# Storing each scale row four times, so that a scale transfer's outermost dimension is 16 rows in place of 4

**Profiler page.** One profiled execution on the slowest core, in us unless ns is written; L12 is line 12 of the kernel. 1 busy time (PEld: TensorE's weight loads), 2 busy tenths in 40 slices (PEclk: granted clock), 3 DMA queues, 4 the chain that ended last, 5 costly groups with the idle time before them and its releaser, 6 DMA issues.

```text
span 236.5 us, 4028 instructions; the slowest of 8 cores (225.6 to 236.5 us)
## 1 busy us (share of the span) xinstructions
PE 204.5 (86%) x1334; PEld 183.8 (78%) x1341; DVE 162.5 (69%) x301; ACT 136.8 (58%) x327; POOL 117.8 (50%) x108
## 2 busy tenths in 40 slices
PE   8686988389784999999999995999699999995992
PEld 5565676348674998898998974898599999995982
DVE  2454468527856248989779894588946879869594
ACT  2053367436564417489587774685476777683860
POOL 3122354455256146589576539518934315227571
PEclk9857799959999559999999998899999999999795
DMA  5844784332645142433604744162000000000002
GB/s 115 236 152 135 230 231 138 139 120 62 198 157 164 69 133 62 148 94 105 172 3 64 199 148 125 47 150 106 14 3 0 3 0 1 4 0 0 3 0 89
DMA packets 11852, 22.57 MB, mean 95 GB/s; under 512 B 1204, under 2 KB 1718, under 8 KB 11832
## 3 DMA queue, kind: packets, MB, share of 16 engines
q1 hardware_dynamic: 11832, 22.32, 32.2%
HBM read 21.79 MB, written 0.53 MB: 94 GB/s over the span
## 4 chain that ended last, share of the span: by engine, by line
PE 36%; DMA 22%; DVE 15%; POOL 10%; issue 7%; SPq 5%; ACT 4%; DVEq 0%; POOLq 0%; ACTq 0%
DMA s_stage<-wq_scales 10%; DMA s_stage<-wk_scales 9%; PE y_ps L948 5%; PE s_ps L913 5%; PE t_ps L922 4%; PE o_ps L934 4%; PE a_ps L874 4%; SPq L376 3%; POOL w_stage L440 3%; DMA s_stage<-wv_scales 3%; PE b_ps L874 2%; POOL prob L453 2%; PE a_ps L886 2%; PE b_ps L886 2%; PE y_ps L990 2%
## 5 line engine op out<-in xcount | busy, mean ns | idle before, releaser
L440 POOL TENSOR_TENSOR w_stage<-w_stage,s_stage 128x512 f32<-128x512 f32 x31 | 42.9, 1387 | 55.5 <-DMA s_stage<-wk_scales 21.1
L453 POOL TENSOR_TENSOR prob<-prob,row_inv 128x512 f32<-128x512 f32 x32 | 35.3, 1108 | 33.3 <-DVE row_inv L742 33.3
L561 ACT ACTIVATE prob<-s_ps,neg_max 128x256 f32<-128x256 f32 x64 | 29.6, 470 | 14.6 <-PE t_ps L922 9.9
L922 PE MATMUL t_ps<-ident,prob 128*128 128x128 f32 x128 | 21.1, 290 | 17.1 <-POOL prob L453 16.3
L745 DVE TENSOR_TENSOR pT_lo<-t_ps,pT_hi 128x512 fp32r<-128x512 f32 x32 | 21.9, 683 | 16.6 <-ACT pT_hi L567 16.5
L567 ACT ACTIVATE pT_hi<-t_ps 128x512 fp32r<-128x512 f32 x32 | 19.1, 597 | 23.5 <-PE t_ps L922 23.5
L922 PEld LDWEIGHTS t_ps<-ident,prob 128*128 128x128 f32 x128 | 15.3, 147 | 20.5 <-POOL prob L453 18.2
L737 DVE TENSOR_REDUCE neg_max<-s_ps 128x2 f32<-128x512 f32 x32 | 21.8, 682 | 3.4 <-PE s_ps L913 3.3
L913 PE MATMUL s_ps<-kT_hi,qT_hi 128*128 128x256 f32 x64 | 20.2, 316 | 0.5 <-DVE kT_lo L694 0.5
L750 DVE SCALAR_TENSOR_TENSOR oT_lo<-o_ps,bias,oT_hi 128x256 fp32r<-128x256 f32 x32 | 15.2, 476 | 6.9 <-ACT oT_hi L572 6.9
L572 ACT ACTIVATE oT_hi<-o_ps,bias 128x256 fp32r<-128x256 f32 x32 | 15.1, 472 | 6.8 <-PE o_ps L934 6.0
(11 more groups left out here) (183 smaller groups left out, 566.9 us busy)
## 6 DMA issues: line engine op xcount, KB each, us to landing
w_stage<-wq_codes SPq DMA_DIRECT2D x8, 256.0 KB
s_stage<-wq_scales SPq DMA_DIRECT2D x8, 256.0 KB
w_stage<-wk_codes SPq DMA_DIRECT2D x8, 256.0 KB
s_stage<-wk_scales SPq DMA_DIRECT2D x8, 256.0 KB
w_stage<-wv_codes SPq DMA_DIRECT2D x8, 256.0 KB
s_stage<-wv_scales SPq DMA_DIRECT2D x8, 256.0 KB
w_stage<-wo_codes SPq DMA_DIRECT2D x8, 256.0 KB
s_stage<-wo_scales SPq DMA_DIRECT2D x8, 256.0 KB
```

The source lines that it names most:

```text
L440: pool.tensor_tensor(w_stage[b][:, :], w_stage[b][:, :], s_stage[b][:, :], ALU.mult).then_inc(w_prod, 1)
L453: pool.tensor_tensor(prob[:, n % 2, :, :], prob[:, n % 2, :, :], row_inv[:, n % 2, :].unsqueeze(2).to_broadcast([P, QC, S]), ALU.mult).the ...
L561: e = act.activation(prob[:, n % 2, q, :], s_ps[n % 2][:, q * S:(q + 1) * S], ACT.Exp, bias=neg_max[:, n % 2, q:q + 1], accum_out=row_sum[ ...
L922: mm = pe.transpose(t_ps[:, k * S + q * P:k * S + (q + 1) * P], prob[:, n % 2, q, k * P:(k + 1) * P], ident[:, :])
```

**Old kernel.**

- time, median of 3 runs (lowest to highest): 238.28 us (234.55 to 239.47)
- the profiled execution's own time: 238.28 us
- its span, first to last instruction, on the slowest core: 236.5 us
- TensorE busy: 204.5 us (86%)
- VectorE / ScalarE / GpSimd busy: 162.5 / 136.8 / 117.8 us
- mean granted clock of TensorE on that core: 0.910
- share of DMA waits in the chain that ended last: 22%

**Computes.**

```python
def _mxfp4_matmul(x, codes, scales, block_size=32):
    w = codes * jnp.repeat(scales, block_size, axis=0)
    return x @ w

q = _mxfp4_matmul(x, wq_codes, wq_scales) + bq        # x: (B, 256, 256), wq: (256, 2048)
k = _mxfp4_matmul(x, wk_codes, wk_scales) + bk
v = _mxfp4_matmul(x, wv_codes, wv_scales) + bv
...
scores = jnp.einsum('bqhd,bkhd->bhqk', q, k) / jnp.sqrt(jnp.float32(HEAD_DIM))
attn = jax.nn.softmax(scores, axis=-1)
out = jnp.einsum('bhqk,bkhd->bqhd', attn, v).reshape(B, S, NUM_HEADS * HEAD_DIM)
return _mxfp4_matmul(out, wo_codes, wo_scales) + bo   # wo: (2048, 256)
```

**Change tried.** The host repeats every scale row four times, so a block's scales are 16 rows of 512 in DRAM (32 KB in place of 8 KB). The transfer reads each row 8 times in place of 32. The partitions receive the same values as before, 256 KB a transfer, by one instruction on the same queue. Codes, buffers, semaphores and the plan are as they were.

```diff
--- before.py
+++ after.py
@@ -29,6 +29,7 @@
 CORES = 8
 BLOCK = 32
 GROUP = 64
+QUEUES = 16
 LN_EPS = 1e-5
 RMS_EPS = float(np.finfo(np.float32).eps)
 BF16_1E8 = float(np.float32(1.0011717677116394e-08))
@@ -374,7 +375,7 @@
                 m, g = BLOCKS[i]
                 wait(sp, w_lo, i - NST + 1)
                 sp.dma_start(w_stage[i % NST][:, :], codes[m][g]).then_inc(w_in[i % NST], 16)
-                rows = scales[m][g].unsqueeze(1).to_broadcast([P // BLOCK, BLOCK, GW])
+                rows = scales[m][g].unsqueeze(1).to_broadcast([QUEUES, P // QUEUES, GW])
                 sp.dma_start(s_stage[i % NST][:, :], rows).then_inc(w_in[i % NST], 16)
 
             def load_tern(k):
@@ -1019,13 +1020,18 @@
         return np.ascontiguousarray(array.reshape(shape).transpose(order))
 
 
+    def each_queue(scale_rows):
+
+        return np.repeat(scale_rows, QUEUES * BLOCK // P, axis=1)
+
     shared = {}
     for m in "qkv":
         shared[f"w{m}_codes"] = rows(a[f"w{m}_codes"], DC, P, G, VG * HD, order=(2, 1, 0, 3)).reshape(G, P, GW)
-        shared[f"w{m}_scales"] = rows(a[f"w{m}_scales"], DC, P // BLOCK, G, VG * HD,
-                                      order=(2, 1, 0, 3)).reshape(G, P // BLOCK, GW)
+        shared[f"w{m}_scales"] = each_queue(rows(a[f"w{m}_scales"], DC, P // BLOCK, G, VG * HD,
+                                                 order=(2, 1, 0, 3)).reshape(G, P // BLOCK, GW))
     shared["wo_codes"] = rows(a["wo_codes"], G, VG, P, D, order=(0, 2, 1, 3)).reshape(G, P, GW)
-    shared["wo_scales"] = rows(a["wo_scales"], G, VG, P // BLOCK, D, order=(0, 2, 1, 3)).reshape(G, P // BLOCK, GW)
+    shared["wo_scales"] = each_queue(rows(a["wo_scales"], G, VG, P // BLOCK, D,
+                                          order=(0, 2, 1, 3)).reshape(G, P // BLOCK, GW))
     shared["biases"] = np.concatenate([rows(a[f"b{m}"], H, HD, order=(1, 0)) for m in "qkv"], axis=1)
     shared["bo"] = np.ascontiguousarray(a["bo"].reshape(1, D))
     shared["w_fc"] = rows(a["W_fc"].T, DC, P, HID // GW, GW, order=(0, 2, 1, 3)).reshape(TP // 2, P, GW)
```

**Effect.** Faster: a run takes 8.6% less time than it did.

| | before | after |
|---|---|---|
| time, median (lowest to highest), 12 runs each | 237.79 us (233.94 to 239.78) | 216.43 us (214.41 to 231.23) |
| ratio, with its 95% interval | | 0.914 [0.909, 0.920] |
| span of the profiled slowest core | 236.5 us | 215.0 us |
| mean granted clock of TensorE on it | 0.910 | 0.949 |

The change takes 8.6% off the kernel's time. The prediction was 212 us in a range of 202 to 224. In some of these runs the cores of one die had a lower clock (0.797 to 0.813 in the run of 231.23 us, where the other die had 0.951 to 0.973); the ratio leaves such runs out.

A forecast was written before the change was run, and what follows sets the result against it. Scale transfers on four DMA engines were taken to hold the kernel up to 177 us, with TensorE bounding the gain: 236.5 - 26 is 210.5, with time outside the span about 212 us, range 202 to 224.

The forecast's parts named there:

- Four engines read from the slices: Up to 177 us, slices at 62 to 69 GB/s, near four engines' 73, mean only four engines carry a scale transfer.
- The price of 3.6 us for 256 KB on four engines: Before the change, each scale transfer takes 3.6 us on four engines, and 32 of them 115 us.
- the 47 us of everything else: Four engines' share of the other 13.9 MB over 16 engines; with the scales, busy some 160 of 177 us.
- 0.9 us for a scale transfer, 76 us of DMA in all: With 16 rows all engines share: 0.9 us a scale transfer, about 76 us of DMA for the whole kernel.
- The long DMA waits leave the chain: Scale waits of 12 to 13 us in the chain go, as blocks land a few us after issue.
- A third of TensorE's bound withheld for VectorE and GpSimd: Of 39 us TensorE could save, 26 counted on, as VectorE (88% busy) and GpSimd become the next waits.
- The pace of 7.0 matmul records per us: TensorE's full-clock pace in the unstarved stretch; at it, 10 to 94 and 127.8 to 177.4 us take 54 and 40 us.
- The clock: TensorE's clock was 0.82 from 10 to 94 us; the forecast pace of 7.0 per us assumed full clock.
- What follows the weights stays: After 177.4 us there are no weights to wait for, so that part keeps its length.
- The way to the other side: Packets already spread over all engines, many small pieces slow: kernel stays about 237 us; chance of within 2%: 0.06.

**Why the prediction was right, and where its terms were off.**

**The main cause.** A scale transfer with an outermost dimension of 4 was carried by 4 of the 16 DMA engines, and the backlog on these four delayed the products of codes and scales, and through them TensorE: GpSimd stood idle before its products for 55.5 us, waiting for scales, and for 31.0 us after the change. With 16 rows all engines carry it, and the kernel went from 237.79 to 216.43 us, a ratio of 0.914 [0.909, 0.920]. Two runs separate this from the other thing the change did, fewer reads of each row. With the four rows in DRAM as they were, but each row sent by a transfer of its own with an outermost dimension of 32, the kernel took 218.48 us. With 128 rows in DRAM, none read twice, but an outermost dimension of 4, it took 237.97 us. The load queue's packets say the same: 11832 with 4, 11960 with 8 and 12216 with 16, steps of exactly 32 transfers times the engines added. So does the share of the DMA engines that are busy where little but scales is under way: 0.26 of sixteen with an outermost dimension of 4, 0.54 with 8. With 16 only the count of packets shows it.

**Four engines read from the slices.** The prediction inferred four engines from slices of the kernel before in which the rate sank to 62 to 69 GB/s, near the 73 GB/s that it worked out for four engines as a quarter of 293 for sixteen. The four engines are right, by the packets and the shares just given (the kernel with 128 rows in DRAM, outermost dimension 4 as well, also shows 0.26, from 148 to 150 us at 100 GB/s), but that the figures met was luck. The slice at 69 GB/s runs from 76.9 to 82.8 us. Here it is in two parts, after another stretch of the kernel before (length, busy us of TensorE, its weight loads, VectorE, ScalarE and GpSimd with their instructions, clock, DMA share, GB/s):

```profile
43.00:46.00 3.00, 0.62 (x6) 0.42 (x4) 1.83 (x4) 1.05 (x2) 1.12 (x2) 1.00 0.26 101
76.90:80.00 3.10, 3.02 (x19) 3.03 (x19) 0.79 (x3) 1.51 (x5) 0.57 (x2) 0.68 0.28 106
80.00:82.80 2.80, 2.80 (x15) 2.80 (x15) 0.56 (x1) 1.02 (x4) 0.49 (x1) 0.50 0.07 26
```

Where about four engines are busy (share 0.26 and 0.28) they move 101 to 106 GB/s and not 73; the slice came to 69 because the DMA was nearly idle in its second part. The two slices at 62 GB/s, from 53.2 and from 88.7 us, also hold parts with few engines busy: a share of 0.15 at 38 GB/s from 54 to 58 us, and of 0.13 at 19 GB/s from 89 to 93 us. The price of 3.6 us for 256 KB on four engines, 115 us for 32 of them, was therefore too high: at 101 GB/s it is 2.6 us and 83 us, an estimate from the first line. With the 47 us of everything else, taken as the prediction had it, these engines are then busy for some 130 us of the 177 and not 160. The load on four engines was heavy still, but less than the prediction held, and the gain did not hang on this sum.

**0.9 us for a scale transfer, 76 us of DMA in all.** The sum was slightly low. The queue took 37.5% of sixteen engines' 215.0 us, that is 80.6 us for the same bytes (76.2 before, 32.2% of 236.5). With 28 x 240 KB of scales left out of the changed kernel it took 28.4% of 208.4 us, 59.2 us; that is 0.8 us less for each 256 KB, near the 0.9. From issue to landing a block's scales took 4.2 to 5.2 us by their medians, which is the "few us" that was forecast.

**The long DMA waits leave the chain.** Only in part. The chain's longest scale wait, 13.14 us at 10 us, has gone, and DMA fell from 22% of the chain to 12%, but a scale wait of 10.39 us stayed at 30.31 us (12.06 us at 33.80 before). In the changed kernel all sixteen engines are full there. Its DMA from 28 to 42 us:

```profile
DMA packets 1664, 3.52 MB, mean 251 GB/s; under 512 B 175, under 2 KB 177, under 8 KB 1664
...
q1 hardware_dynamic: 1664, 3.52, 99.9%
```

The queue's packets fill 99.9% of sixteen engines for 14 us. No engine is left there to spread the work to; fewer bytes did help: with most scale bytes left out the share of busy DMA engines from 34 to 41 us fell from 1.06 to 0.36, and TensorE was busy 6.66 of these 7 us in place of 5.24. The forecast had put this wait at nothing.

**A third of TensorE's bound withheld for VectorE and GpSimd.** The prediction worked out 39 us as the most that TensorE could save, withheld 13 of them for waits on VectorE and GpSimd, and forecast 26. Measured at the last product of codes and scales the gain was 21.4 us (177.4 to 156.0 us). The pace of 7.0 matmul records per us, taken from the unstarved stretch, was nearly met after 127.8 us (223 in 32.2 us, 6.9), but from 10 to 94 us it was 6.0 (500 in 84 us). Part of what held it there was DMA again. With 28 x 240 KB of scales left out and every engine's work kept, the changed kernel has these rows:

```profile
L442 POOL TENSOR_TENSOR w_stage<-w_stage,s_stage x31: 1267/1300/1743, 14.9 to 150.4; 128x512 f32<-128x512 f32 x31
```

```profile
10.00:94.00 84.00, 79.77 (x539) 72.07 (x539) 71.53 (x115) 57.45 (x139) 54.26 (x41) 0.95 0.46 121
```

The last product starts at 150.4 us, 27.0 us ahead of the kernel before, the stretch has 539 records (6.4 per us), and the kernel takes 211.83 us. So in the profiled executions the changed kernel missed the 39 us by 17.6 us. Of these 5.6 us went with the scale bytes, and 12.0 us, close to the 13 withheld, stayed without them. The term that was mis-sized is thus the DMA's after the change: it was put at nothing and measured 4.6 us of the kernel's time, about what the forecast was short (4.4 us).

What makes up the other 12.0 us is not shown. GpSimd, which the prediction named, did not become a longer wait: its part of the chain that ended last fell from 10% before to 8% after, and is 2% with the scale bytes left out. VectorE's rises from 15% to 21% and 24%, and it is 78% busy from 10 to 94 us after the change (65.61 of 84.00 us); it is a likely next limit, though no run took load off it. And part is no wait at all: in the row above TensorE is busy 79.77 of 84.00 us, at 148 ns a record, against 141 ns (33.06 us, 235 records) in the stretch from which the pace of 7.0 was taken.

**The clock.** The forecast's pace was one at full clock (1.00 in the earlier trace rows), so it held a gain in clock within it. From 10 to 94 us the mean granted clock was 0.82 before and 0.93 after. In the kernel before it was 1.00 from 43 to 46 us and 0.50 from 80 to 82.8 us (the rows above), and one of its falls stood right behind an idle TensorE: from 75 to 77 us TensorE was busy for 0.03 us, and from 77 to 82 us its clock was 0.60. That the idle time brought the fall is not shown. The two rows:

```profile
75.00:77.00 2.00, 0.03 (x1) 0.03 (x1) 1.03 (x2) 0.00 (x0) 1.92 (x2) 1.00 0.26 99
77.00:82.00 5.00, 5.00 (x28) 5.00 (x29) 1.35 (x3) 2.53 (x9) 1.04 (x1) 0.60 0.21 78
```

TensorE's waits for the softmax norm on GpSimd, which stands in the order behind products that waited for scales, fell in all from 16.3 us before to 4.2 us after:

```profile
PE t_ps L922 <- POOL prob L453: 16.3, 7, 4.6
```

```profile
PE t_ps L923 <- POOL prob L454: 4.2, 2, 4.0
```

What the clock alone gave back was not measured apart from the waits.

**What follows the weights stays.** Right: 59.1 us from the last product to the end before, 59.0 after.

**The way to the other side**, that packets were spread already and small pieces were slow: a scale row is 512 values of 4 bytes, 2 KB, in both kernels and in the two runs named here, and the pages of all four count 10648 packets of 512 B or more. With one transfer for each scale row the kernel was fast (218.48 us), with 128 separate rows at outermost dimension 4 as slow as before (237.97 us). The size of the pieces was not the cause.

**What to carry to other kernels.**

Read the outermost dimension of every transfer, above all of a broadcast: `(4, 32, 512)` and `(16, 8, 512)` carry the same bytes, and here the second was worth 8.6% of the kernel. In the profile the sign was a consumer that waits for DMA (22% of the chain) while the mean DMA share is low (0.46 from 10 to 94 us); then cut out a few microseconds of such a wait and see whether the share rests at a fraction, as 0.26 here for four of sixteen engines, and count packets against a variant. A mean over a slice that is partly idle can mislead, as 69 GB/s did here. Copies in DRAM are one way to get the dimension; transfers of one row each with the broadcast outermost took 2 us more here, little beyond the noise, but need no change of the data.

**What the runs showed of the hardware that was not expected.**

- Eight engines did as well as sixteen: 216.79 us against 216.43 us. With eight the queue's packets took 75.8 us of sixteen engines (35.2% of 215.3 us), with sixteen 80.6 us for the same 22.32 MB.
- A busy DMA engine moved more when fewer were at work: with a share of 0.26, 101 GB/s, which is about 24 GB/s for each busy engine; with all sixteen busy from 28 to 42 us of the changed kernel 251 GB/s, about 16 each. The two stretches carried different mixes of loads, so how much of this is due to the number of engines is not shown.
- The rate of sixteen full engines isn't a constant either, while the 293 GB/s worked out before from busy time and bytes was taken for a fixed rate: in the changed kernel it was 335 GB/s from 30 to 34 us and 222 GB/s from 34 to 41 us.
